# Four message-passing layers on one core: running sums in steps of 32 tiles, terms in their own order, one column block on ScalarE

**Profiler page.** One profiled execution on the slowest core, in us unless ns is written; L12 is line 12 of the kernel. 1 busy time (PEld: TensorE's weight loads), 2 busy tenths in 40 slices (PEclk: granted clock), 3 DMA queues, 4 the chain that ended last, 5 costly groups with the idle time before them and its releaser, 6 DMA issues. The chain is left out here.

```text
span 3446.2 us, 55150 instructions
## 1 busy us (share of the span) xinstructions
PE 2705.8 (79%) x15942; PEld 2134.5 (62%) x15942; DVE 2779.3 (81%) x5714; ACT 1208.5 (35%) x2268; POOL 2284.3 (66%) x2358
## 2 busy tenths in 40 slices
PE   5519989898999804999999996888847888879892
PEld 5507777676777604888888884444415666656661
DVE  8757989888797829999999996888825898888883
ACT  0005656565564403666666662000001211212220
POOL 0277777777676267777777773655534777777774
PEclk8557999999998957999999998999956999999896
DMA  3031111111111022222111112333301221211211
GB/s 115 9 109 17 19 32 18 31 18 33 15 18 30 18 53 75 25 24 26 25 24 26 24 21 57 110 111 109 95 18 35 38 49 36 55 46 41 49 36 24
DMA packets 154215, 147.75 MB, mean 43 GB/s; under 512 B 62464, under 2 KB 136198, under 8 KB 150973
## 3 DMA queue, kind: packets, MB, share of 16 engines
q1 hardware_dynamic: 85628, 123.39, 12.4%
q0 software_dynamic: 68544, 23.89, 6.7%
HBM read 117.10 MB, written 30.02 MB: 43 GB/s over the span
## 5 line engine op out<-in xcount | busy, mean ns | idle before, releaser
L658 POOL DMA_INDIRECT gat<-table,istage x1800 | 1873.1, 1041 | 585.4 <-issue 493.7
L1919 PE MATMUL p_ends<-onehot,stat_m 128*112 128x448 bf16 x4000 | 975.2, 398 | 43.7 <-DVEq L1719 32.9
L1919 PEld LDWEIGHTS p_ends<-onehot,stat_m 128*112 128x112 bf16 (+1 forms) x4000 | 889.9, 305 | 109.4 <-issue 82.8
L1119 DVE TENSOR_SCALAR onehot<-iota_lo,lstage 128x448 bf16<-128x448 f16 x1000 | 360.3, 373 | 95.3 <-PE p_ends L1919 95.2
L658 POOL DMA_INDIRECT gat<-table2f,istage x200 | 208.3, 1042 | 149.1 <-ACT wide L964 95.0
L853 ACT ACTIVATE hid<-p_pair,b1c 128x512 f32<-128x512 f32 x200 | 126.5, 684 | 497.1 <-PE p_pair L2249 497.1
L2115 PE MATMUL p_pair<-stat_m,tabs 112*112 112x512 f16 x800 | 196.7, 390 | 62.8 <-DVE stat_m L1470 62.8
L1999 PEld LDWEIGHTS p_pair<-w,hid 128*128 128x128 f32 x1600 | 209.8, 205 | 50.5 <-issue 48.8
L788 ACT ACTIVATE ea<-iota_lo,lstage 128x448 f16<-128x448 f16 x200 | 122.1, 658 | 331.9 <-PE p_ends L1919 266.1
L1470 DVE TENSOR_SCALAR stat_m<-onehot,row_lo 112x1536 f16<-112x1536 f16 (+1 forms) x400 | 185.9, 516 | 44.3 <-DVE wide L1827 25.7
L1999 PE MATMUL p_pair<-w,hid 128*128 128x32 f32 x1600 | 216.3, 287 | 0.0
(11 more groups left out here) (330 smaller groups left out, 5361.5 us busy)
## 6 DMA issues: line engine op xcount, KB each, us to landing
onehot<-digits_t SPq DMA_DIRECT2D x100, 336.0 KB, 4.0
gat<-table,istage POOLq DMA_INDIRECT x1800, 2.4
running<-wide SPq DMA_DIRECT2D x15, 1280.0 KB, 4.7
stat_m<-starts SPq DMA_DIRECT2D x10, 1600.0 KB, 6.4
onehot<-digits_t SPq DMA_DIRECT2D x50, 224.0 KB
stat_m<-digits_t SPq DMA_DIRECT2D x50, 178.5 KB
starts<-wide SPq DMA_DIRECT2D x1, 8000.0 KB, 23.5
packed<-digits_t SPq DMA_DIRECT2D x25, 280.0 KB, 4.3
```

Source lines behind the costliest of these rows:

```text
L658: pool.indirect_dma_start(row(s, t, d), None, table, bass.IndirectOffsetOnAxis(istage[:, s, d, t:t + 1], 0)).then_inc(landed[s], 16)
L1119: row = v.tensor_scalar(onehot_row(4, g, 0, k), iota_lo[0:EP, :], lstage[:, s, 0, t:t + 1], None, ALU.is_equal)
L1919: last = te.matmul(acc, masks[:, s, q, :, g * og + k], onehot_row(ring, g, d, k), start=False, stop=False, skip_group_check=True)
```

**Old kernel.**

- median of 3 runs: 3448.83 us (3445.82 to 3449.4)
- profiled execution, its time: 3448.05 us
- its span: 3446.2 us
- VectorE, TensorE, GpSimd, ScalarE busy: 2779.3, 2705.8, 2284.3, 1208.5 us
- 1420 to 2060 us (layer 1), 640 us: PE 587.78, DVE 598.20, POOL 504.62, ACT 403.43 us
- 2140 to 2400 us (layer 2), 260 us: PE 209.68, DVE 222.94, POOL 155.08, ACT 18.05 us
- 2480 to 3400 us (layer 3), 920 us: PE 737.45, DVE 696.14, POOL 613.62, ACT 161.12 us

**Task.**

```python
edge_index = jnp.stack([src, dst])
h = jnp.maximum(_layernorm(x), 0.0)
x = x + _L0_gnn_ref(h, edge_index, ...)   # two MLPs per edge, reflections; sums at src and at dst
h = jnp.maximum(_layernorm(x), 0.0)
x = x + _L1_gnn_ref(h, src, dst, edge_weight)  # rational messages; sums at src
h = jnp.maximum(_layernorm(x), 0.0)
x = x + _L2_gnn_ref(h, edge_index, ...)   # h[src]*norm; sums at dst, then node products
h = jnp.maximum(_layernorm(x), 0.0)
x = x + _L3_gnn_ref(h, edge_attr_16, ...) # a 16x16 matrix per edge; sums at dst
```

**Modification.** The scans go over 32 tiles (one pair) after every pair instead of 160 after every fifth, and so do their stores. The 16-bit terms are written in the order in which they lie in memory, and the messages are read across instead. In layer 2 the last of four blocks of one-hot columns is built on ScalarE in two steps, as relu(1 - |row - digit|).

```diff
-BP = BT // (2 * CT)
+ST = 2 * CT
-                def scan_block(link, o):
-                    at = bass.ds(o * BT, BT)
+                def scan_pair(link, o):
+                    at = bass.ds(o * ST, ST)
                     for f in range(C):
                         last = v.tensor_tensor_scan(wide[:, at, f], same[:, at], wide[:, at, f],
                                                     tail[:, f:f + 1], ALU.mult, ALU.add)
                     link(last)
-                    link(v.tensor_scalar(tail[:, :], wide[:, bass.ds(o * BT + BT - 1, 1), :]...
+                    link(v.tensor_scalar(tail[:, :], wide[:, bass.ds(o * ST + ST - 1, 1), :]...
 # layer 0; layers 2 and 3 likewise
-                with dve.Fori(0, BLOCKS - 1) as o:
-                    with dve.Fori(0, BP) as k:
-                        j = o * BP + k
-                        pair0(Chain(...), j + 1, j)
-                    scan_block(cb.link, o)
+                with dve.Fori(0, PAIRS - 2) as j:
+                    c0 = Chain(dve, s_chain[0], j * F0)
+                    pair0(c0, j + 1, j)
+                    scan_pair(c0.link, j)
 # store_running
-                    sp.dma_start(running_rows[:, bass.ds(o * (BT * C), BT * C)],
-                                 wide[:, bass.ds(o * BT, BT), :]...
+                    sp.dma_start(running_rows[:, bass.ds(o * (ST * C), ST * C)],
+                                 wide[:, bass.ds(o * ST, ST), :]...
 # split3, layer 1
-                parts = [part_b[:, q].rearrange("p c t -> p t c") for q in range(3)]
-                c.link(v.tensor_copy(parts[0], msg), ...)
-                c.link(v.tensor_tensor(mt[:, :, 0, :], msg, parts[0], ALU.subtract), ...)
-                c.link(v.tensor_copy(parts[1], mt[:, :, 0, :]), ...)
-                c.link(v.tensor_tensor(parts[2], mt[:, :, 0, :], parts[1], ALU.subtract), ...)
+                parts = [part_b[:, q] for q in range(3)]
+                across = msg.rearrange("p t c -> p c t")
+                rest = mt[:, :, 0, :].rearrange("p c t -> p c t")
+                c.link(v.tensor_copy(parts[0], across), ...)
+                c.link(v.tensor_tensor(rest, across, parts[0], ALU.subtract), ...)
+                c.link(v.tensor_copy(parts[1], rest), ...)
+                c.link(v.tensor_tensor(parts[2], rest, parts[1], ALU.subtract), ...)
 # split_message, layer 0 (and its first half on ScalarE likewise)
-                    v.tensor_tensor(part_h[:, 1, 0].rearrange("p c t -> p t c"), m[:, :, 0, :],
-                                    part_h[:, 0, 0].rearrange("p c t -> p t c"), ALU.subtract)
+                    v.tensor_tensor(part_h[:, 1, 0], m[:, :, 0, :].rearrange("p t c -> p c t"), part_h[:, 0, 0],
+                                    ALU.subtract)
 # layer 2, VectorE
-                        columns(2, i_next, 1 - s, chunk + 1, (2, 3))
+                        columns(2, i_next, 1 - s, chunk + 1, (2,))
 # layer 2, ScalarE: column2 one chunk ahead of rows2_of, TensorE's pick waits for both
+                def column2(i, s, chunk):
+                    act.wait_ge(s_lob[2][s], (i + 1) * 16)
+                    act.wait_ge(s_picked[2], (chunk + 1) * UN[2])
+                    act.wait_ge(s_column, chunk + 1)
+                    nc.scalar.activation(away, digits_of(2, s)[0:NP, 0, :], ACT.Abs, bias=row_lo[:, B - 1:B],
+                                         scale=-1.0).then_inc(s_away, 1)
+                    act.wait_ge(s_away, chunk + 1)
+                    nc.scalar.activation(oht[2][:, s, B - 1, :], away, ACT.Relu, bias=ones[0:NP, 0:1],
+                                         scale=-1.0).then_inc(s_column, 1)
```

More of the change, by code:

```diff
@@ L58 @@
 SHARED = CT // OG - SG
-LAG = 2
 AHEAD = 4
@@ L317, in gnn_program @@
         s_ohs = sem("s_ohs")
+        s_away = sem("s_away")
+        s_column = sem("s_column")
         s_turned = sem("s_turned")
@@ L504, in store_running @@
                 def store_running(k, o):
-                    sp.wait_ge(s_blk, o + (k * BLOCKS + 1))
-                    sp.dma_start(running_rows[:, bass.ds(o * (BT * C), BT * C)],
-                                 wide[:, bass.ds(o * BT, BT), :].rearrange("p t c -> p (t c)")).then_inc(s_sd, 16)
+                    sp.wait_ge(s_blk, o + (k * PAIRS + 1))
+                    sp.dma_start(running_rows[:, bass.ds(o * (ST * C), ST * C)],
+                                 wide[:, bass.ds(o * ST, ST), :].rearrange("p t c -> p (t c)")).then_inc(s_sd, 16)
                 sp.wait_ge(s_dig, 4)
@@ L529, in load_low2 @@
                     if not first:
-                        sp.wait_ge(s_oht[2], 2 * i + s - 1)
+                        sp.wait_ge(s_picked[2], (2 * i + s) * UN[2] + 1)
                     at = bass.ds((i * (2 * CT) + (s * CT + CT - PT[2])) * EP, PT[2] * EP)
@@ L556, in sorted_order @@
                 load_digits(0, 0, first=True)
-                with sp.Fori(1, BP + 2) as k:
+                for k in (1, 2):
                     load_digits(0, k)
-                with sp.Fori(0, BLOCKS - 2) as o:
-                    load_digits(0, o * BP + (BP + 2))
+                with sp.Fori(0, PAIRS - 3) as o:
+                    load_digits(0, o + 3)
                     store_running(0, o)
[L563 to L569, removed]
+                for o in range(PAIRS - 3, PAIRS):
+                    store_running(0, o)
                 sp.wait_ge(s_rows, 2)
@@ L583, in sorted_order @@
                 load_low2(1, 0)
-                with sp.Fori(1, BP + LAG + 1) as i:
-                    load_digits2(i)
-                with sp.Fori(0, BLOCKS - 2) as o:
+                load_digits2(1)
+                with sp.Fori(0, PAIRS - 3) as o:
+                    load_digits2(o + 2)
                     store_running(1, o)
[L588 to L592, removed]
                 load_digits2(PAIRS - 1, more=False)
-                store_running(1, BLOCKS - 1)
+                for o in range(PAIRS - 3, PAIRS):
+                    store_running(1, o)
                 sp.wait_ge(s_rows, 4)
@@ L598, in sorted_order @@
                 load_digits(3, 0, first=True)
[L599 to L605, removed]
+                load_attributes(1)
+                load_digits(3, 1)
+                with sp.Fori(0, PAIRS - 2) as o:
                     store_running(2, o)
[L607 to L610, removed]
+                    load_attributes(o + 2)
+                    load_digits(3, o + 2)
+                for o in range(PAIRS - 2, PAIRS):
+                    store_running(2, o)
             sp.wait_ge(s_flag, 1)
@@ L713, in get_last @@
                 def get_last(k):
-                    pool.wait_ge(s_sd, 16 * BLOCKS * (k + 1))
+                    pool.wait_ge(s_sd, 16 * PAIRS * (k + 1))
                     for g in range(G):
@@ L773, in parts0 @@
                 for d in ends_of:
-                    last = nc.scalar.activation(part_h[:, 0, d].rearrange("p c t -> p t c"), m[:, :, d, :], ACT.Copy)
+                    last = nc.scalar.activation(part_h[:, 0, d], m[:, :, d, :].rearrange("p t c -> p c t"), ACT.Copy)
                 last.then_inc(s_p1, 1)
@@ L957, in sorted_order @@
                 square_root(5, stat[:, 2, :], stat[:, 1, :])
+                away = packed16[0:NP, 0:PT[2] * EP]
+                def column2(i, s, chunk):
[7 more added lines that the diff above has]
+                                         scale=-1.0).then_inc(s_column, 1)
@@ new lines, in rows2_of @@
+                def rows2_of(i, s):
+                    act.wait_ge(s_gat[2][s], (i + 1) * ((CT - PT[2]) * 16))
+                    nc.scalar.activation(wide[:, bass.ds(i * (2 * CT) + s * CT, CT - PT[2]), :],
+                                         gat[:, s, 0:CT - PT[2], 0:C], ACT.Copy).then_inc(s_gfree[2], 1)
+                    act.wait_ge(s_folded[2], (2 * i + s + 1) * UN[2] + RING[2])
+                    nc.scalar.activation(wide[:, bass.ds(i * (2 * CT) + (s * CT + CT - PT[2]), PT[2]), :],
+                                         p_folded[s][0:EP, 0:PT[2] * C].rearrange("p (t c) -> p t c", c=C),
+                                         ACT.Copy, scale=1.0 / SCALE16).then_inc(s_put_in[2], 1)
@@ L959, in sorted_order @@
                 act.sem_inc(s_gfree[2], 2)
                 act.sem_inc(s_put_in[2], 2)
[L961 to L970, removed]
+                act.sem_inc(s_column, 1)
@@ L971, in sorted_order @@
+                column2(0, 0, 0)
+                with act.Fori(0, PAIRS - 1) as i:
+                    column2(i, 1, 2 * i + 1)
+                    rows2_of(i, 0)
+                    column2(i + 1, 0, 2 * i + 2)
+                    rows2_of(i, 1)
+                column2(PAIRS - 1, 1, CHUNKS - 1)
+                for s in range(2):
+                    rows2_of(PAIRS - 1, s)
                 hidden2(sorted_step)
@@ L1141, in split3 @@
             def split3(c, msg, meanwhile=lambda k: None):
-                parts = [part_b[:, q].rearrange("p c t -> p t c") for q in range(3)]
```

(55 more changed lines are left out.)

**Effect.** Slower: a run takes 5.9% more time than it did.

The changed kernel takes 3651.45 us (3648.68 to 3656.57) against 3448.45 us: 1.059 times the time of before, 95% interval 1.057 to 1.061, so 203 us slower. Its profiled execution has a span of 3651.3 us, before 3446.2 us.

The account below looks back on a forecast made before the run. No engine was taken as full: layers 0 to 2 loop between VectorE and TensorE, layer 3 between gathers and VectorE. Terms -32 -22 +5 -8 -18 = -75 us gave 3374 us, 8 in 10 between 3320 and 3425.

Parts of the forecast that it names:

- The step that failed: Scans after each pair: 3 us fit into waits every pair has, 7 us stopped the others; layer 0 about 0, layer 2 +5.
- Scans, their size: Scans over 32 tiles: 0.17 us each, 2.7 us a pair, 3 with the carry, against 1.4 before.
- the way to a loss: Scans of 0.3 us or more: 90 us more per layer on VectorE, half in the open, near 3490 us; slower 0.08.
- Layer 2: One column less on VectorE gives about half a microsecond per chunk, -22 us; the scans after each pair cost +5.
- Layer 1: Terms written in order, about 1.0 us shorter per chunk, end in TensorE's wait for the mask, 32.9 us: about -32.
- The terms in layer 0: Of the 1253 ns split, 0.6 us is gained back twice a pair, set against the scans: layer 0 about 0.
- Layer 3: Loop of gathers and VectorE: -8 us, since VectorE waits for gathers there.
- The layer ends: Last scan about 4.5 us shorter, smaller store 1.5 us sooner: 6 us on the chain, three times, -18.

**Why the prediction was wrong.**

**The cause.** After every pair VectorE scans 16 channels (3.04 us) before it builds the columns that TensorE needs next. In layer 0 TensorE stands still for 2.93 us, and its granted clock then falls from 1.00 to 0.50, that is from 2.4 to 1.2 GHz, for some 7 or some 30 us: eight one-hot matmuls take 3.35 us in place of 2.00. Before, VectorE scanned at 5 places of the layer, now at 25. With TensorE filled by zeros in just this wait, the granted clock of layer 0 went from 0.77 to 1.00 and its loop from 1081.2 to 890.6 us; with the scans in two halves, waits of about 1.2 us and no other work added, the loop took 891.4 us. So the clock in layer 0 costs 190 us, nearly the whole of the 203. With scans and stores in blocks of 160 again and the rest of the change kept, the kernel took 3390.67 us, 261 us less than the changed one; the other 71 us of these are what the scans cost besides, and the 58 us that the terms and the column give (3390.67 against 3448.45) about make up for them. The Trainium skill's page "TensorE: Matmul & The Clock Gate" says in "What's actually happening" that "the default state is throttled, and activity releases the throttle"; the trace agrees, with 0.50 after the wait and 1.00 when it is filled.

**The step that failed:** that the 3 us of scans after a pair fit into waits that every pair has, while the 7 us of a block stop the others, and so about 0 in layer 0 and +5 in layer 2. They do not fit. With the clock held at 1.00 by zeros, a pair of layer 0 took 36.4 us with its scan, and 33.5 us where no scan stood in the kernel with blocks: 2.9 us for a scan of 3.04 us. And the prediction had no term for the clock behind the wait, which was the larger part: in the changed kernel the pairs of layer 0 took 45 us on average (22 stores from 339.3 to 1286.0 us), 11.5 us above the 33.5.

The trace of before held the counterexample, at one of its five scans in layer 0:

```profile
481.68 2.82 PE L2012 MATMUL p_ends<-stat_m,tabs 112*119 112x384 f16 x8 [6.56 <-DVE stat_m L1470]
...
486.43 3.26 PE L1919 MATMUL p_ends<-onehot,stat_m 128*112 128x448 bf16 x8
```

TensorE waits 6.56 us, and the one-hot matmuls after it take 3.26 us against 2.00. Such an event cost about 11 us (five pairs between two stores took 183.4 us against 5 times 34.5), not the 7.2 us of the scan. A scan of less than half the length thus cost as much, and five times as often.

**Scans, their size: right.** 16 scans over 32 tiles were put at 2.7 us and took 3.04, with 0.19 us from one to the next. The prediction sought the way to a loss in scans of 0.3 us and more; it lay in what the wait does to TensorE. (It put that way at 3490 us. Its own terms give about 3510: half of 90 us in three layers, 135 us, on 3448 less 32, 22 and 18.)

**Layer 2: the column right, the scans not.** One block of columns less on VectorE was put at -22 us; with scans in blocks of 160 layer 2's loop fell from 375.6 to 349.7 us, -26. The scans after every pair then cost 54 us there (403.4 against 349.7) and not 5: with TensorE filled by zeros in that layer too, the loop took 386.8 us, so some 17 us of these were the clock's, and 37 us the scans' own time.

**Layer 1: the steps right, what they free was wrong.** The four steps of the terms were taken 1.0 us shorter per chunk and became 1.65 us shorter (166.8 to 84.1 us over 50 chunks). That was to remove a wait of TensorE for VectorE, 32.9 us in all, for -32. The wait stayed (38.8 us after), and the layer's loop went from 743.6 to 748.6 us. VectorE's wait for gathered rows there grew from 0.4 to 57.9 us. GpSimd had no time left before: between 1400 and 1900 us it was busy for 394.3 us, its 363 gathers spent 100.8 us in issue and waited 5.2 us for VectorE, which fills the 500 us. So GpSimd's gathers set the period, as the trace shows it; no run changed the gathers.

**The terms in layer 0: about right.** The subtraction was to gain 0.6 us twice a pair, some 30 us in the layer, set off against the scans. It went from 1253 to 582 ns, and a pair without a scan from 34.5 to 33.5 us. With scans in blocks and the terms in order the loop fell from 902.8 to 863.5 us; not all of these 39 us are the terms' own time, since the granted clock from 360 to 1150 us was 0.94 before and 0.97 there.

**Layer 3: the waits right, the sign wrong.** -8 us was forecast, and its loop took 8 us more (741.3 to 749.7); with scans in blocks it took 744.3. Before, VectorE waited 63 us there for gathers (42.5 and 20.5 us), and after it no longer did, so most of what the scans add went into waits. The granted clock over the loop fell too, from 0.95 to 0.89, but a lower clock cost this layer little beside layer 0.

**The layer ends: right.** The stretches outside of the loops gained 14.5 us for 18 forecast; at the last layer's end the first fetch began 5.6 us after the last scan's start, 12.9 before.

Sum: scans and stores after every pair +261 us (3651.45 against 3390.67 in blocks), terms and column -58 us (3390.67 against 3448.45).

**What to carry to other kernels.**

A wait put into a dense stream of matmuls can cost its own length and, on top, what TensorE loses at half clock behind it. The trace of the kernel before shows the second part, in the matmuls after a wait of the same kind. Both belong in the price of each event, and so one long stop cut into five shorter ones can cost five times as much: here each cost about 11 us, with 7.2 us of scans or with 3. Cut a stop until TensorE's waits mostly leave the clock alone (waits of about 1.2 us here, granted clock 0.95), or keep TensorE busy through them. And before a wait for one engine is counted as gain, look whether another engine runs without a pause beside it: here GpSimd did, with its gathers.

**What the runs showed of the hardware.**

The clock did not come back at once with the work. From 745 to 772 us TensorE was busy for the whole 27 us by the trace, and the granted clock stayed at 0.50; after the next wait it was back within some 7 us. What decides between the two is open. The Trainium skill's page "TensorE: Matmul & The Clock Gate" says in "What's actually happening" that activity releases the throttle; this stretch does not fit it plainly, though the profile only models where a matmul ends, so that a TensorE shown as busy need not have been at its peak.

Matmuls of zeros hold the clock: with 14 of them, 2.81 us, in the wait of each pair, it was 1.00 from 360 to 1150 us of layer 0, and 0.77 without them.

A scan has a large fixed part. 16 scans take 7.19 us over 160 tiles and 3.04 us over 32, that is 2.0 ns per element ((449 - 190) / 128) and about 125 ns apart from that; a plain float32 subtraction goes by 1.07 ns an element (411 ns for 256, 686 ns for 512). The Trainium skill's page "DVE: opcode table, instruction layouts, handler registers and perf-mode slots", section "Datapath and trigger behaviour", says that the built-in scan runs at half throughput; the trace agrees, with 2.0 against 1.07 ns. These scans also read and write every sixteenth float32, and no run shows what that step costs them.

16-bit values across memory are dear on VectorE. A cast of 256 float32 values that writes them across took 708 ns; written in order, with the float32 source read across instead, it took 378 ns. The subtraction that also reads a 16-bit term went from 1269 to 414 ns in the same way.
